# Paired transposes, spread Gram portions and five picked fields per tile in a recommendation tower

### Which function is being tuned?

```python
e = jnp.stack([tbl_0[ids[:, 0]], ..., tbl_31[ids[:, 31]]], axis=1)   # (2048, 32, 256)
dots = jnp.einsum('bnd,bmd->bnm', e, e)
z = dots[:, iu, ju]                                                # pairs i < j
h = jnp.concatenate([z, dense_ctx], axis=1)                        # (2048, 512)
h = jnp.maximum(h @ W_top1 + b_top1, 0.0)                          # (2048, 512)
h = jnp.maximum(h @ W_top2 + b_top2, 0.0)                          # (2048, 256)
y = h @ W_top3                                                     # (2048, 1)
```

### Which lines change?

Every tile but the first now has five picked fields; before, tiles of five and four alternated. A tile with five picked fields has 27 gathers, one with four 28. Up to the last tile, the programs of TensorE, VectorE and ScalarE go through the pairs two at a time (a turn): both pairs are transposed (or copied) first, and then comes the rest of the work of each. The two portions of a Gram step, which came three and four pairs after the last pair of their step, come two and four pairs after it, and the picks and layers have other places.

```diff
--- before.py
+++ after.py
@@ -25,7 +25,7 @@
 FG = 4
 PAIR = 2
 PARTS = 3
-PICKED = [0] + 7 * [5, 4] + [5]
+PICKED = [0] + 15 * [5]
 
 
 def spans(picked):
@@ -42,17 +42,17 @@
 RING = 20
 TR_SLOTS = 4
 
-LAG = 3
 SHARES = [range(0, 4), range(4, 8)]
+LAGS = [2, 4]
 UNITS = [(0, 1), (2, 3)]
 LAST_UNITS = [(0, 1), (2,), (3,)]
 LAST_LAG = 2
 HOT_LEAD = 3
 SPLIT_AT = [0, 3, 6, 9, 12]
 FIRST_PICK_AT = [3, 6, 9, 12, 15]
-PICK_AT = {4: [4, 6, 9, 11], 5: [4, 6, 8, 10, 12]}
-LAYER1_AT = {0: [0], 1: [1], 2: [2, 3]}
-LAYER2_AT = 5
+PICK_AT = {4: [6, 8, 9, 11], 5: [6, 8, 9, 11, 12]}
+LAYER1_AT = {0: [0, 1], 2: [2, 3]}
+LAYER2_AT = 4
 LAYER3_AT = 7
 PLAIN_LAYER1_AT = [9, 10, 11, 12]
 
@@ -108,6 +108,16 @@
         return max(first_gather(t) + n for n, (s0, _, ns, _) in enumerate(SPANS[t])
                    if s0 < (s + 1) * SS and s0 + ns > s * SS) // PAIR
 
+    def turns():
+
+        together = (first_pair(LAST) + 1) // 2
+        return [(2 * m, 2 * m + 1) for m in range(together)] + [(q,) for q in range(2 * together, NQ)]
+
+    def place_of(q):
+
+        t = max(t for t in range(NT) if first_pair(t) <= q)
+        return t, q - first_pair(t)
+
     def plain(t):
 
         return t >= NT - 2
@@ -124,11 +134,10 @@
     def shares_due(q):
 
         due = []
-        for t in {tile_of(gathers_of(min(p, NQ - 1))[0]) for p in (q - LAG - 2, q) if p >= 0}:
+        for t in sorted({tile_of(gathers_of(min(p, NQ - 1))[0]) for p in (q - LAGS[-1], q) if p >= 0}):
             for s in range(STEPS):
-                at = last_pair(t, s) + (LAG if t < LAST else LAST_LAG)
-                for k, groups in enumerate(SHARES):
-                    if min(at + (k if t < LAST else 0), NQ) == q:
+                for lag, groups in zip(LAGS, SHARES):
+                    if min(last_pair(t, s) + (lag if t < LAST else LAST_LAG), NQ) == q:
                         due.append((t, s, groups))
         return due
 
@@ -433,9 +442,11 @@
                 last.then_inc(layer3_done, 1)
 
             pe.wait_ge(ident_ready, 1)
-            for t in range(NT):
-                for i, q in enumerate(pairs_of(t)):
+            for turn in turns():
+                for q in turn:
                     transpose_pair(q)
+                for q in turn:
+                    t, i = place_of(q)
                     for due in shares_due(q):
                         multiply(*due)
                     for u, f in picks_due(t, i):
```

### Where does the old version spend its time?

The page is one execution under the profiler, slowest core; times in us unless marked ns, Lnnn a source line. Parts: engine busy times, 40 slices in busy tenths (PEclk is TensorE's granted clock), DMA queues, the critical chain, the costliest instruction groups (busy, mean ns, idle before and its releaser), DMA issues.

```text
span 593.4 us, 29555 instructions
## 1 busy us (share of the span) xinstructions
PE 534.9 (90%) x13240; PEld 488.4 (82%) x13240; DVE 305.2 (51%) x1031; ACT 265.8 (45%) x633; POOL 427.6 (72%) x451
## 2 busy tenths in 40 slices
PE   2777889999899999999899999998999999997977
PEld 1766778889798988989798998988888997996876
DVE  2988526555464536545284554644455563633350
ACT  2765425354453624445161544543354552532651
POOL 6777777777777777777777777777777777777700
PEclk9989899999999999999999999999999999998999
DMA  6776343443444344443433434343444434347300
GB/s 176 241 258 192 109 124 109 113 117 108 122 113 122 109 113 116 112 123 109 123 107 112 120 112 122 108 123 106 114 121 113 120 107 121 109 115 248 107 26 1
DMA packets 31170, 72.96 MB, mean 123 GB/s; under 512 B 10674, under 2 KB 15300, under 8 KB 30788
## 3 DMA queue, kind: packets, MB, share of 16 engines
q0 software_dynamic: 21312, 58.22, 34.3%
q1 hardware_dynamic: 9444, 12.61, 7.2%
q10 hardware_dynamic: 288, 0.23, 0.1%
HBM read 70.16 MB, written 0.01 MB: 118 GB/s over the span
## 4 chain that ended last, share of the span: by engine, by line
PE 81%; POOL 9%; issue 7%; ACT 1%; DMA 1%; DVE 0%; ACTq 0%; POOLq 0%
PE pick_ps L390 28%; PE gram_ps L373 19%; PE tr_ps L352 16%; PE mlp_ps L405 10%; POOL emb L338 9%; PE mlp_ps L424 5%; PE mlp_ps L416 3%; PE mlp_ps L431 2%; ACT wide L272 1%; DMA emb<-tables,rows 1%; ACT h L571 0%; DMA base<-table_base 0%; ACT h L577 0%; ACT xt L247 0%; DVE y L502 0%
## 5 line engine op out<-in xcount | busy, mean ns | idle before, releaser
L338 POOL DMA_INDIRECT emb<-tables,rows x444 | 426.8, 961 | 136.8 <-issue 129.9
L390 PE MATMUL pick_ps<-hot,parts 128*128 128x128 bf16 x3264 | 199.3, 221 | 2.3 <-issue 2.1
L247 DVE COPY xt<-tr_ps 128x512 f32<-128x512 f32 (+1 forms) x128 | 80.8, 646 | 232.5 <-PE tr_ps L352 210.8
L390 PEld LDWEIGHTS pick_ps<-hot,parts 128*128 128x128 bf16 x3264 | 189.5, 99 | 6.9 <-issue 3.8
L352 PE MATMUL tr_ps<-ident,emb 128*128 128x128 f32 x888 | 137.9, 282 | 35.3 <-issue 18.6
L373 PE MATMUL gram_ps<-xt 128*32 128x32 f32 x8192 | 129.1, 200 | 14.8 <-issue 10.7
L373 PEld LDWEIGHTS gram_ps<-xt 128*32 128x32 f32 x8192 | 102.0, 110 | 47.8 <-issue 42.3
L352 PEld LDWEIGHTS tr_ps<-ident,emb 128*128 128x128 f32 x888 | 99.9, 144 | 41.0 <-issue 37.1
L247 ACT COPY xt<-tr_ps 128x512 f32<-128x512 f32 (+1 forms) x128 | 75.6, 608 | 115.4 <-PE tr_ps L352 107.5
L558 ACT COPY xt<-pick_ps 128x256 f32<-128x256 f32 x68 | 42.1, 619 | 158.1 <-PE pick_ps L390 138.3
L484 DVE TENSOR_SCALAR hot<-want,row_of 128x128 bf16<-128x128 uint16 x544 | 96.8, 278 | 12.7 <-PE pick_ps L390 12.5
(11 more groups left out here) (21 smaller groups left out, 110.7 us busy)
## 6 DMA issues: line engine op xcount, KB each, us to landing
emb<-tables,rows POOLq DMA_INDIRECT x444
stage<-picked SPq DMA_DIRECT2D x10, 512.0 KB
want<-picked_ids SPq DMA_DIRECT2D x15, 160.0 KB, 3.5
parts<-w_last SPq DMA_DIRECT2D x1, 2048.0 KB, 9.8
w_sb<-w SPq DMA_DIRECT2D x1, 1024.0 KB, 8.0
w_sb<-w SPq DMA_DIRECT2D x1, 512.0 KB, 8.2
out<-y SPq DMA_DIRECT2D x16, 0.5 KB
dots<-low SPq DMA_DIRECT2D x14, 7.5 KB
```

The source lines that it names most:

```text
L247: return copy(here.rearrange("p h s (a f) -> p a h s f", f=nf), src)
L338: nc.gpsimd.indirect_dma_start(out=emb[:, g % RING, :], out_offset=None, in_=tables, in_offset=bass.IndirectOffsetOnAxis(ap=rows[:, g:g + ...
L390: last = nc.tensor.matmul(pick_ps[:, h, :], parts[:, i, f, v, h * P:(h + 1) * P], hot[:, n % 2, v, :], start=(v == 0 and i == 0), stop=(v ...
```

### What were the times without the change?

| | |
|---|---|
| time, median of 3 runs | 592.83 us (591.62 to 594.22) |
| profiled execution, its own time | 595.18 us |
| its span | 593.4 us |
| mean granted TensorE clock | 0.988 |
| TensorE matmul busy | 534.9 us (90%), 13240 instructions |
| TensorE weight load busy | 488.4 us (82%) |
| GpSimd busy | 427.6 us (72%), 444 of its 451 instructions are gathers |
| VectorE busy | 305.2 us (51%) |
| ScalarE busy | 265.8 us (45%) |

### Did it help?

Run time went up by 3.0%.

The changed kernel took 605.56, 610.12 and 613.81 us, against 592.23 us before (median of 4). The ratio is 1.0304, with a 95% interval of 1.0267 to 1.0342: about 18 us slower. Runs more than 1.5% above the fastest of the same kernel are left out of the medians: here one of 617.0 us, and further down two, of 604.54 and 606.25 us, of the kernel with the picks alone. The profiled execution is the fastest of these runs (605.56 us, span 603.8 us), and the one before, of 595.18 us, was 3 us above its median, so the two traces show 10.4 us of the loss, not all of it.

What follows compares the result with a forecast made beforehand. The beat of the gathers on GpSimd was taken to set the end, with TensorE close behind. Seven gathers less give 8.8 us, less 1.8 for the denser schedule: 7 us gained, 585.8 us, range 580 to 593.

Steps and rivals of the forecast that it cites:

- The gain of seven gathers: On GpSimd: seven gathers less at 1.25 us each take off 8.8 us, and the end moves as much if TensorE follows.
- The slack of TensorE: TensorE, busy about 97%, has about 3% of slack: 16 us over the 520 us of the steady part.
- that TensorE would find 11 us elsewhere: On TensorE: about 11 us come from faster Gram portions (0.1 us on each of 128 is 13 us) and fewer changeovers.
- the strongest way to the other side: Gram portions stay slow, picks wait for ACT copies (some 8 us), TensorE binds: about 603 us; chance of slower 0.12.

Runs made afterwards that it cites:

- both edits: The changed kernel with the seven added picks cut to 2 matmuls each and layers 2 and 3 one pair later: 586.3 us, ratio 0.9898.

### Why was the prediction wrong?

**The main cause.** TensorE, which kept up with the gathers before, can't keep up after, for two reasons of about the same size. The seven added picks give it some 20 us of matmuls (7 x 2.85 us), and the new order, with layer 2 one pair earlier, makes it wait for ScalarE in the dense layers (7.7 us for layer 2, 1.2 before). With five picked fields in the old order the kernel took 599.8 us, 7.7 us more than before. With the whole change but layers 2 and 3 one pair later it took 600.9 us, against about 610 us for the change as it is, so the places of the layers cost 9 us. With the later layers and the seven added picks cut to 2 matmuls each it took 586.3 us, below the 592 us before and close to the 585.8 us of the forecast: without these two the rest of the change gains. The loss shows in the trace as a backlog: at the last gather TensorE had 6 gathers to transpose before and 17 after. The ring of 20 buffers hides it from GpSimd for half of the run: over the gathers 81 to 134 the transposes come 13.9 us behind their gathers on average (6.2 before), but GpSimd is held up only from 307.6 us on.

**The gain of seven gathers: right, where TensorE doesn't bind.** The prediction took 8.8 us off GpSimd's path, 7 gathers of 1.25 us. With a third of every pick's matmuls left out, before and after, the change gained 7.3 us (594.8 to 587.5 us). With all matmuls in, the gathers of the changed kernel ended at 564.0 us, as before (564.3), since GpSimd stood waiting for buffers.

**The slack of TensorE: over-stated.** The prediction read 67.45 and 68.71 us busy of 70 as 3% of slack, 16 us in all. But a gap is slack only where the engine waits for the work of the one that sets the pace, here ahead of transposes, which need the gathers. The gaps of TensorE before, from 100 to 540 us (busy, mean ns of one, idle time before):

```profile
L352 PE MATMUL tr_ps<-ident,emb 128*128 128x128 f32 x704 | 106.4, 276 | 3.7 <-issue 3.6
L373 PE MATMUL gram_ps<-xt 128*32 128x32 f32 x6528 | 106.3, 200 | 12.0 <-issue 8.3
```

Only 3.7 us stand ahead of transposes; 12.0 us lie inside the Gram portions. With a third of the picks' matmuls left out, where TensorE has time to spare, the first grew to 43.4 us, and the second stayed at 12.6:

```profile
L352 PE MATMUL tr_ps<-ident,emb 128*128 128x128 f32 x697 | 108.7, 280 | 43.4 <-issue 37.2 <-DMA emb<-tables,rows 5.3
L373 PE MATMUL gram_ps<-xt 128*32 128x32 f32 x6528 | 105.0, 202 | 12.6 <-issue 9.9
```

With the five picks in the old order they fell to 0.3 and 8.4 us:

```profile
L373 PE MATMUL gram_ps<-xt 128*32 128x32 f32 x6336 | 102.0, 200 | 8.4 <-issue 4.6
L352 PE MATMUL tr_ps<-ident,emb 128*128 128x128 f32 x672 | 101.1, 276 | 0.3
```

So some 7 of the 16 us could be used. The times say much the same: seven gathers less alone would give 583.3 us (592.1 - 8.8), and that kernel is 16.5 us above it, 5.5 more than the 11 that the prediction's sum leaves if nothing is found elsewhere. Busy shares didn't tell the kernels apart: 67.83 and 68.61 us of 70 in the changed kernel, which is behind, and 67.29 and 67.92 in the one of 586.3 us, which isn't.

**The step that failed: that TensorE would find 11 us elsewhere.** To fit the added matmuls, the prediction expected 0.1 us less for each of 128 Gram portions, and less change between transposes and other work. From the start of one group to the start of the next, in the timelines from 100 to 540 us, a pair's transposes went from 0.507 to 0.477 us, 6.5 us over 218 pairs; a Gram portion with all that follows it up to the next work went from 1.13 to 1.09 us, 5 us over 128. But with five picks in the old order the portion also fell, to 1.06 us; the 1.09 us hold the new waits of layer 2, 7.7 us in the whole run; and the pick with what follows it went from 2.71 to 2.78 us, 5 us over 75. What was found was spent again. From the transposes of the gathers 81 to 134 to those of the gathers 377 to 430 (the mean start of each), TensorE took 386.3 us with five picks in the old order and 387.3 us in the changed kernel, so in this stretch the order gave nothing; and it came to the first of them 3.8 us later. Why the new order falls behind so early was not tried. With layers 2 and 3 later the portion takes 0.99 us and the same stretch 379.4 us, but that trace is of the fastest run of its kernel, and the kernel's time (600.9 us) is no better than that of the old order with the same picks (599.8 us), so no net gain of the order is shown.

**The waits: the right kind, the wrong place.** The prediction named as the strongest way to the other side, at 603 us, that TensorE binds and that picks close together wait for the copy that frees their buffer. TensorE binds, but the waits for that copy came to 0.6 us from 100 to 540 us, where some 8 us were reckoned for them. That 603 us lies near the measured 610 is therefore in part luck. The wait that counts is that of layer 2, which the prediction didn't price. Two views of the changed kernel, TensorE and then ScalarE, show how it comes about:

```profile
134.91 2.05 PE L414 MATMUL mlp_ps<-dots,w_sb 128*128 128x128 f32 x16
136.79 1.04 PE L361 MATMUL tr_ps<-ident,emb 128*128 128x128 f32 x8
137.76 1.00 PE L382 MATMUL gram_ps<-xt 128*32 128x32 f32 x64
139.67 2.05 PE L433 MATMUL mlp_ps<-h,w_sb 128*128 128x128 f32 x16 [0.91 <-ACT h L584]
```

```profile
137.87 0.74 ACT L256 COPY xt<-tr_ps 128x256 f32<-128x256 f32 x2 [3.05 <-PE tr_ps L361]
138.47 1.15 ACT L584 ACTIVATE h<-mlp_ps,b_sb 128x128 f32<-128x128 f32 x4
```

Layer 1 (L414) is done at 137 us, and ScalarE is idle. But its program copies the transposes of the turn first, so it waits 3.05 us for them, and activates only at 138.47; that ends at 139.62, and layer 2 starts at 139.67. By the program this happens in the tiles where the activation falls into the same turn as layer 2; the trace has 7 such waits from 100 to 540 us. With layers 2 and 3 one pair later the waits of layer 2 fell from 7.7 to 1.2 us in the whole run.

**Why the parts don't add.** The time is set by the slower of two paths. The order alone, with the old count of picks, cost 3.7 us. It had 8.8 us of waits for layer 2 too, but TensorE was little further behind the gathers at the end (11.4 us) than near the start (10.6 us): under the beat of 444 gathers most of these waits didn't add up. On top of the five picks the order cost about 10 us, since there TensorE had no time ahead of transposes left (0.3 us). In the same way the cut of the seven picks alone gave back 6 us and the later layers alone 9, and both 24. In the cut alone, layer 3 waited 10.8 us where it had waited 2.4, since the pick that went had covered ScalarE's second activation.

What stays open: why equal Gram portions take between 0.7 and over 2 us, in every kernel here, was not tried, nor what the new order costs near the start.

### What carries over to other kernels?

When two engines run level, moving work from one to the other gains only if the receiver has real slack: count the gaps in which it waits for the pace-setter, not all of its idle time, and look how far it is behind when the pace-setter ends. A deep ring of buffers can hide such a backlog from the pace-setter for a long time. When a loop is regrouped, go through the program of every engine for what now stands ahead of a result that another engine needs; one copy placed first can hold a chain of layers. And a long piece of work that is taken off a busy engine may have covered a wait, so a cut alone can't price it.

### What did the runs show of the hardware?

Taking matmuls from TensorE made the kernel before slower: with a third of the picks' matmuls left out it took 594.8 us, not 592.1 (ratio 1.0046, 1.0026 to 1.0066). Its granted clock was 0.951 to 0.968 over eight runs, where the kernel before had 0.977 to 0.991. The trace is of the slowest of the eight (599.0 us, clock 0.957). Two stretches of it (start and end, length, busy us of matmuls, weight loads, VectorE, ScalarE, GpSimd, then the clock):

```profile
530.00:540.00 10.00, 4.40 (x158) 3.82 (x156) 3.64 (x10) 2.87 (x7) 7.57 (x8) 0.84 0.83 302
570.00:580.00 10.00, 5.64 (x148) 4.97 (x146) 2.23 (x9) 6.32 (x23) 0.00 (x0) 0.72 0.01 2
```

TensorE was busy for about half of each, and the clock fell below full speed around them, so part of the work of the last tiles ran at the lower of its two levels (1.2 in place of 2.4 GHz). Its gathers ended 2.9 us earlier than in the full kernel (561.4 to 564.3 us), and the work after them took longer (35.8 to 29.1 us to the end). That the clock is the cause is read from these rows and was not tried by itself. The Trainium skill, "TensorE: Matmul & The Clock Gate", section "What's actually happening", describes such a gate that activity opens and idleness closes; these rows agree with it.

The times of the kernel with later layers, whose end TensorE sets, spread from 597.3 to 604.1 us; those with both edits, where the gathers set the end, from 585.7 to 587.2 us, and those before from 589.9 to 594.4 us. With a third of the picks' matmuls left out the kernel before spread from 594.1 to 599.0 us, so the engine that sets the end isn't all of it; the cause was not tried.
